# State-space loop: distances 4 to 7 of tiles 2 to 6 computed in the tile's own step beside two units taken first, and the skip term of tiles 1 to 7 formed on ScalarE

## What was changed

- `filler` gives step 2 six units and step 4 five, and shifts the places: steps 3 to 5 use places 0 to 4, step 6 places 0, 1, 2, 3 and 5.
- In steps 2 to 6 TensorE and ScalarE take the units of places 0 and 1 at the start of the step, before the transposes of what is left at the chunk ends (`left_at_chunk_end`); place 1 used to stand behind the projections (in step 6, which has none, behind `chunk_updates`).
- Step t leaves distances 4 to 7 of tile t+1 to the next step for tiles 2 to 6 (before: 6 and 7). In that step VectorE does distance 4, the multiplication of the first unit, distances 5 to 7, and the multiplication of the second unit.
- The skip term of tiles 1 to 7 is written by ScalarE in eight scalings of 128x128, ahead of its copies of the transposed states; VectorE adds the distance 0 term to it with one operation more, and its eight skip operations of each tile fall away.
- From step 2 on, the transposes of the feed-forward input and their copy follow the last input projection.
- In step 6 VectorE does the multiplication of the last unit ahead of distances 6 and 7 of tile 7. Semaphores of two sums are joined into one.

```diff
 def filler():
-    places = {t: range(1, 6) for t in (2, 3, 5, 6)}
-    places[4] = places[7] = range(6)
+    places = {t: (0, 1, 2, 3, 4) for t in (3, 4, 5)}
+    places[2] = places[7] = range(6)
+    places[6] = (0, 1, 2, 3, 5)
...
+    def first_pairs(t):
+        return 3 if 2 <= t < NT - 1 else FIRST_PAIRS
...
     def tensor(pe):
...
         def step(t, q, more, more2):
             if more2:
                 input_transposed(t + 2)
-            if not more:
+            if t >= 2:
                 shared(t, 0)
+            if 2 <= t < NT - 1:
+                shared(t, 1)
             left_at_chunk_end(t)
-            if more:
-                shared(t, 0)
             chunk_updates(t)
             if more2:
                 pe.wait_ge(s_u, 4 * t + 2)
                 projection_in(t + 2, 0)
                 projection_in(t + 2, 1)
-            shared(t, 1)
+            if not more:
+                shared(t, 1)
             states_transposed(t)
             shared(t, 2)
             from_states(t)
...
-            ffn_input_transposed(t)
+            if t < 2:
+                ffn_input_transposed(t)
             if more2:
                 pe.wait_ge(s_pos, t + 3)
                 projection_in(t + 2, 3)
+            if t >= 2:
+                ffn_input_transposed(t)
             router(t)
...
     def scalar(act):
...
+        def skips(t, q):
+            act.wait_ge(s_xc, t + 1)
...
+            for m in range(MC):
+                nc.scalar.activation(y[q][:, m, :], xc[q][:, m, :], ACT.Identity,
+                                     scale=chan[:, m, 6:7]).then_inc(s_skip, 1)
...
-            shared(t, 1)
+            if not more:
+                shared(t, 1)
+            if more:
+                skips(t + 1, 1 - q)
             states_transposed(t)
             shared(t, 2)
...
     def vector(dve):
...
-                    chain(t, nc.vector.tensor_tensor(four(y[q], 0), four(v[0], 0), weight(0), ALU.mult))
+                    if t == 0:
+                        chain(t, nc.vector.tensor_tensor(four(y[q], 0), four(v[0], 0), weight(0), ALU.mult))
+                    else:
+                        chain(t, nc.vector.tensor_tensor(four(tmp, 0), four(v[0], 0), weight(0), ALU.mult))
+                        dve.wait_ge(s_skip, MC * t)
+                        chain(t, nc.vector.tensor_tensor(y[q][:], y[q][:], tmp[:], ALU.add))
...
         def step(t, q, more, more2):
+            f = first_pairs(t)
+            if 2 <= t < NT - 1:
+                inside_chunks(t, q, [f + 1])
+                shared(t, 0)
+                f += 1
             if 0 < t < NT - 1:
-                inside_chunks(t, q, range(FIRST_PAIRS + 1, Q))
-            if t > 0:
-                skip(t, q)
+                inside_chunks(t, q, range(f + 1, Q))
+            done["chain"] = 0
+            if 2 <= t < NT - 1:
+                shared(t, 1)
             offset_added(t)
             if more:
                 softplus(t + 1)
-            shared(t, 0)
+            if not more:
+                shared(t, 0)
             states(t, q)
             if more:
                 running_sums(t + 1, 1 - q)
-            shared(t, 1)
+            if not more:
+                shared(t, 1)
...
             ffn_input(t)
+            shared(t, 5)
             if more and not more2:
                 inside_chunks(t + 1, 1 - q, range(FIRST_PAIRS + 1, Q))
-            shared(t, 5)
```

More of the change, by code:

```diff
@@ L874, in state_space @@
     s_xc = sem("B_xc")
+    s_skip = sem("B_skip")
     s_pr_mm = sem("B_pr_mm")
@@ L909, in state_space @@
     s_y = sem("B_y")
-    s_ysum = sem("B_ysum")
     s_mean = sem("B_mean")
@@ L913, in state_space @@
     s_sq = sem("B_sq")
-    s_sqsum = sem("B_sqsum")
+    s_sum = sem("B_group_sum")
     s_vcol = sem("B_vcol")
@@ L991, in state_space, with chains @@
     N_W = 16 * 4
-    OWN_F, OWN_C, OWN_B = 2 * MC + 3, 2 * Q - 1 + MC, 2 * (Q - 2) + 3
+    OWN_F, OWN_B = 2 * MC + 3, 2 * (Q - 2) + 3
+    def chains(t):
+        return 2 * Q * t + (MC - 1 if t > 0 else 0)
     def gpsimd(pool):
@@ L1056, in last_products @@
         def last_products(t, q):
-            chunk_products(t, q, range(FIRST_PAIRS, Q))
+            chunk_products(t, q, range(first_pairs(t), Q))
         def step(t, q, more, more2):
@@ L1068, in step @@
                     rsqrt(0, t + 3)
-                chunk_products(t + 1, 1 - q, range(FIRST_PAIRS))
+                chunk_products(t + 1, 1 - q, range(first_pairs(t + 1)))
             rsqrt(1, t)
@@ L1242, in mean @@
             if t in SUMMED:
-                pe.wait_ge(s_ysum, 2 * SUMMED.index(t) + 2)
+                pe.wait_ge(s_sum, 4 * SUMMED.index(t) + 2)
                 of = ysum
@@ L1262, in output @@
             if t in SUMMED:
-                pe.wait_ge(s_sqsum, 2 * SUMMED.index(t) + 2)
+                pe.wait_ge(s_sum, 4 * SUMMED.index(t) + 4)
                 of = sqsum
@@ L1405, in projections_in @@
                                          ACT.Silu).then_inc(s_xz, 1)
+        def skips(t, q):
+            act.wait_ge(s_xc, t + 1)
+            if t == 1:
+                act.wait_ge(a.s_z3, NT)
+            else:
+                act.wait_ge(s_out, t - 1)
+            for m in range(MC):
+                nc.scalar.activation(y[q][:, m, :], xc[q][:, m, :], ACT.Identity,
+                                     scale=chan[:, m, 6:7]).then_inc(s_skip, 1)
         def convolved(t, q):
@@ L1504, in step @@
                 input_transposed(t + 2)
-            if not more:
+            if t >= 2:
                 shared(t, 0)
+            if 2 <= t < NT - 1:
+                shared(t, 1)
             left_at_chunk_end(t)
-            if more:
-                shared(t, 0)
             chunk_updates(t)
             if more2:
-                act.wait_ge(s_chain, OWN_C * (t + 1))
+                act.wait_ge(s_chain, chains(t + 1))
                 projections_in(t + 2, q, [0, 1])
-            shared(t, 1)
+            if not more:
+                shared(t, 1)
+            if more:
+                skips(t + 1, 1 - q)
             states_transposed(t)
@@ L1568, in chain @@
             done["chain"] += len(instructions)
-            dve.wait_ge(s_chain, OWN_C * t + done["chain"])
+            dve.wait_ge(s_chain, chains(t) + done["chain"])
         def back(t, *instructions):
@@ L1704, in gated, with groups_summed @@
                 dve.wait_ge(s_y, t + 1)
-                groups_summed(t, st[:, 0:4, 0:P], y[q], s_ysum)
-        def groups_summed(t, room, of, s_sum):
-            n = 2 * SUMMED.index(t)
+                groups_summed(4 * SUMMED.index(t), st[:, 0:4, 0:P], y[q])
+        def groups_summed(n, room, of):
             nc.vector.tensor_tensor(room, of[:, 0:4, :], of[:, 4:8, :], ALU.add).then_inc(s_sum, 1)
@@ L1715, in squares_summed @@
                 dve.wait_ge(s_sq, t + 1)
-                groups_summed(t, st[:, 4:8, 0:P], sq, s_sqsum)
+                groups_summed(4 * SUMMED.index(t) + 2, st[:, 4:8, 0:P], sq)
         def centred(t, q):
@@ L1803, in step @@
             centred(t, q)
+            f = first_pairs(t + 1)
             if more:
@@ L1807, in step @@
             if more:
-                inside_chunks(t + 1, 1 - q, range(3, FIRST_PAIRS - 1))
+                inside_chunks(t + 1, 1 - q, range(3, f - 1))
             shared(t, 4)
             if more:
-                inside_chunks(t + 1, 1 - q, [FIRST_PAIRS - 1])
+                inside_chunks(t + 1, 1 - q, range(max(3, f - 1), f))
             variance(t)
             if more:
-                inside_chunks(t + 1, 1 - q, [FIRST_PAIRS], ["moved"])
+                inside_chunks(t + 1, 1 - q, [f], ["moved"])
             output(t)
             if more:
-                inside_chunks(t + 1, 1 - q, [FIRST_PAIRS], ["summed"])
+                inside_chunks(t + 1, 1 - q, [f], ["summed"])
             ffn_input(t)
+            shared(t, 5)
             if more and not more2:
                 inside_chunks(t + 1, 1 - q, range(FIRST_PAIRS + 1, Q))
-            shared(t, 5)
         def last():
```

## What the kernel has to compute

```python
proj = xc @ W_xproj                      # xc: convolved input after silu
dt = softplus(dt_raw @ W_dt + b_dt)
decay = exp(A * dt_cum)
def step(state, inp):
    x_t, dt_t, dec_t, B_t, C_t = inp
    state = state * dec_t[..., None] + (dt_t * x_t)[..., None] * B_t[:, None, None, :]
    y_t = jnp.einsum('bhdn,bn->bhd', state, C_t)
    return (state, y_t)
...
y = y + xh * D_skip[None, None, :, None]     # the skip term; xh is xc by heads
y = y.reshape(b, L, D_INNER) * silu(z)
y = (y - mu) * rsqrt(var + LN_EPS) * ln_g + ln_b
return y @ W_out
...
shared = vmap(lambda w1, w3, w2: swiglu(flat, w1, w3, w2))(sw1, sw3, sw2)
```

## The kernel as it stood

| | before |
|---|---|
| median of 3 runs | 1494.71 us (1494.54 to 1495.18) |
| the profiled execution's own time | 1496.75 us |
| its span in the profile | 1495.0 us |
| TensorE matmuls busy | 1422.0 us (95%) |
| VectorE busy | 707.9 us (47%) |
| ScalarE busy | 385.8 us (26%) |
| GpSimd busy | 266.9 us (18%) |

### One profiled run, no edit

The page is one execution under the profiler, slowest core; times in us unless marked ns, Lnnn a source line. Parts: engine busy times, 40 slices in busy tenths (PEclk is TensorE's granted clock), DMA queues, the critical chain, the costliest instruction groups (busy, mean ns, idle before and its releaser), DMA issues. The chain is left out here.

```text
span 1495.0 us, 20871 instructions
## 1 busy us (share of the span) xinstructions
PE 1422.0 (95%) x8112; PEld 1063.7 (71%) x8112; DVE 707.9 (47%) x1470; ACT 385.8 (26%) x812; POOL 266.9 (18%) x379
## 2 busy tenths in 40 slices
PE   8899999998798999999989989999999999999998
PEld 4556665676677878777776768567868878778776
DVE  0245544549988887678767336511112121121124
ACT  1111221265545544444531210001111111111110
POOL 2011111214244151313324002310000000000003
PEclk9999999999697999999999999999999999999999
DMA  9733327400100122221232349655577577686734
GB/s 368 270 143 113 113 113 279 158 1 1 43 8 1 43 71 64 71 65 50 86 121 77 92 176 339 220 205 214 216 269 288 194 291 258 225 290 229 257 124 161
DMA packets 129888, 235.73 MB, mean 158 GB/s; under 512 B 8203, under 2 KB 40971, under 8 KB 125206
## 3 DMA queue, kind: packets, MB, share of 16 engines
q1 hardware_dynamic: 121846, 214.21, 40.0%
q0 software_dynamic: 4864, 15.21, 2.9%
q10 hardware_dynamic: 3104, 5.31, 1.0%
HBM read 217.34 MB, written 18.94 MB: 158 GB/s over the span
## 5 line engine op out<-in xcount | busy, mean ns | idle before, releaser
L2346 PEld LDWEIGHTS psC<-C_hTs,C_w 128*128 128x128 f32 x1536 | 209.3, 190 | 6.7 <-issue 6.7
L2346 PE MATMUL psC<-C_hTs,C_w 128*128 128x160 f32 x1536 | 212.1, 300 | 0.0
L2552 DVE TENSOR_TENSOR C_hTs<-C_sl,psC 128x160 f32<-128x160 f32 x128 | 41.1, 321 | 209.8 <-ACT C_sl L2422 209.8
L2354 PE MATMUL psC<-C_w,C_hTs 128*128 128x512 f32 x256 | 114.1, 598 | 0.9 <-DVE C_hTs L2552 0.8
L1100 PE MATMUL psAB<-arena,w_in_a 128*128 128x128 f32 x768 | 109.1, 279 | 1.4 <-ACT arena L1473 1.2
L2422 ACT ACTIVATE C_sl<-psC 128x160 f32<-128x160 f32 x128 | 38.9, 304 | 266.0 <-PE psC L2346 193.9
L2275 POOL DMA_INDIRECT C_gathered<-expert_rows,C_slot_i x16 | 16.7, 1046 | 478.6 <-DMA expert_rows<-C_gathered 474.0
L1100 PEld LDWEIGHTS psAB<-arena,w_in_a 128*128 128x128 f32 x768 | 97.7, 194 | 4.8 <-ACT arena L1473 2.2
L341 PEld LDWEIGHTS psAB<-arena 128*128 128x128 f32 x768 | 88.1, 192 | 14.0 <-issue 7.1
L341 PE MATMUL psAB<-arena 128*128 128x128 f32 x768 | 92.6, 278 | 2.1 <-ACT arena L522 1.4
L2354 PEld LDWEIGHTS psC<-C_w,C_hTs 128*128 128x128 f32 x256 | 47.3, 190 | 55.6 <-issue 54.6
(11 more groups left out here) (283 smaller groups left out, 2351.7 us busy)
## 6 DMA issues: line engine op xcount, KB each, us to landing
C_w<-in_ew SPq DMA_DIRECT2D x48, 1024.0 KB, 9.4
C_w<-in_ew SPq DMA_DIRECT2D x16, 2048.0 KB, 10.8
arena<-in_sw SPq DMA_DIRECT2D x96, 256.0 KB, 3.4
arena<-in_ctxT SPq DMA_DIRECT2D x16, 1024.0 KB, 7.0
arena<-in_ctx SPq DMA_DIRECT2D x16, 1024.0 KB, 7.0
w_in_a<-in_ew SPq DMA_DIRECT2D x16, 1024.0 KB, 7.2
C_w<-in_sw SPq DMA_DIRECT2D x8, 1024.0 KB, 15.8
C_w<-in_sw SPq DMA_DIRECT2D x3, 2048.0 KB, 13.2
```

The source lines that it names most:

```text
L2346: mm = nc.tensor.matmul(ps[:, 2 + m % 3, a * CAP:(a + 1) * CAP], w_of(q, a, k, m), xsT[q][:, k, :], start=(k == 0), stop=(k == KD - 1))
L2354: mm = nc.tensor.matmul(ps[:, 5 + q, :], eT[q][:, m, 0:P], w2[q][:, m, :], start=(m == 0), stop=(m == MH - 1))
L2552: nc.vector.tensor_tensor(eT[q][:, m, :], sl[m % 2][:, 0:CAP], ps[:, 2 + m % 3, CAP:2 * CAP], ALU.mult).then_inc(s_e, 1)
```

## Expected

The prediction took TensorE as the limit where the change acts. It summed 6 us (steps 0 and 1), 6 (steps 2 to 5) and 6 (step 6), less 2 (step 7), to 16 us slower: 1511 us, between 1500 and 1521.

## Measured

Change in run time: +2.4%.

The changed kernel took 1530.26 us (median of 4 runs, 1530.12 to 1531.74) against 1494.95 us before: 1.0237 times the time, 95% interval 1.022 to 1.0255, so 35.3 us slower. The profiled executions, with spans of 1528.6 and 1495.0 us, differ by 33.6 us.

The account below looks back on a forecast made before the run.

Parts of the forecast that it names:

- the missing unit behind the mean: Step 6: 0.5 us of waiting for the missing unit, part of the 6 us forecast for that step.
- 6 us were forecast for steps 0 and 1: Steps 0 and 1, without units to hide anything: 3 us slower in each, from the scalings and the extra operation.
- 6 for steps 2 to 5: Steps 2 to 5: 1.5 us slower a step, from back-to-back units and the router's input copy, less a wait that goes.
- 4 for steps 6 and 7: Step 6 was to lose 6 us; step 7 was to win 2 us by its first wait going.
- the scalings ahead of ScalarE's copies of the states: Step 1: TensorE already waits 2.28 us for these copies; eight operations of the scalings' shape ahead of them take 2.44 us.
- VectorE's second operation at distance 0: Steps 0 and 1: this extra operation, 1.22 us, stands ahead of the centring that TensorE waits for next.
- the second of two back-to-back units: Steps 2 to 5: down product waits for the silu and multiplication of the unit just finished, 0.93 us as in step 7.
- the router's wait for the copy of its input: Steps 2 to 5: the copy of the feed-forward input lies open ahead of the router, about 1.2 us by estimate.
- the wait of 0.77 us that was to go: Steps 2 to 5: a wait of some 0.7 us was to go, set against the new waits there.
- the open state recurrence: Step 6: twelve state operations and the copies ahead stand open, about 7 us of waiting where 1.42 us stood.
- The wait of 1.69 us at the start of step 7: Start of step 7: this wait goes, since that multiplication now comes first; 2 us won in the sum.
- The strongest way to the other side: New waits hidden, 1.5 us won in each of steps 2 to 5 and 1.69 in step 7: about 1487 us; faster 0.06.

## Review

### Why the prediction came out too low

The cause of the 35 us: the change takes work off VectorE where TensorE was already busy for 97% of the time (62.66 of 64.60 us in step 2 of the state-space loop), and moves work so that TensorE waits in steps 0, 1 and 6, where there is least to hide a wait. Steps 0 and 1 hold no units (pieces of the shared experts' products that fill TensorE's time), and step 6 no input projections. Steps 0 and 1 lost 13.6 us, step 6 lost 13.4, step 5 lost 5.5, steps 2 to 4 together 3.7, and step 7 gained 2.3. Of the 33.8 us in the traces 22.6 are idle time of TensorE and 11.3 the same matmuls at the lower clock.

That the kernel would be slower was right, and so was the ground for it, that with TensorE so busy there was nothing to win. With only the skip term moved to ScalarE the kernel took 1510.71 us, although VectorE had eight operations fewer per tile.

The forecast was 16 us, 1511 us with a range up to 1521, all of it idle time, and it was mis-sized in two terms.

The first is what every term left out, TensorE's clock. The prediction priced all matmuls at the speed they had. The granted clock fell from 0.82 to 0.74 in step 0 and from 0.98 to 0.90 in step 6, as means over the step of the two levels of 1.2 and 2.4 GHz, and the matmuls of these steps took 4.8 and 4.0 us longer; with 1.0 in step 1, the fall in step 5 and the gain in step 7 it makes 11.3 us. With matmuls of no use put into the waits of steps 0, 1 and 6 the kernel took 1520.52 instead of 1530.26 us: steps 0 and 1 shortened by 11.3 us, and the products from the states of step 0 took 3.79 instead of 7.09 us. In step 6 the clock rose to 1.00 and the output product took 7.03 instead of 9.33 us, but the added matmuls were longer than the waits and used the gain up. The Trainium skill, "TensorE: Matmul & The Clock Gate", section "What's actually happening", says that "the default state is throttled, and activity releases the throttle"; the traces agree in steps 0, 1 and 6, where filled waits kept the clock up. In step 5 they don't show it as clearly: the clock fell to 0.95 in the changed kernel, and with the same waits, 2.29 us the longest, it stayed at 1.00 in the kernel with filled waits elsewhere.

The second is the empty place in step 6, where a unit was taken from between the mean of the layer's normalisation and the output product. The prediction gave "0.5 us for the missing unit behind the mean", a size with no row behind it; it measured 5.19 us of waiting ahead of the output product. A unit of 5.2 us (793.51 to 798.68 us in the timeline before) had hidden VectorE's distance 0, distance 1 and centring there; without it they stand open. With step 6 put back into the old order, but that place still empty, the kernel took 1523.25 us and the wait was still 5.20 us. With the skip operations back on VectorE, and so no second operation at distance 0, the wait was 4.39 us; with that second operation but the unit in its place, the output product followed the unit without a wait. So the empty place makes the wait, and the added operation is about 0.8 us of it.

Of the idle time 6 us were forecast for steps 0 and 1 and 7.8 measured, 6 for steps 2 to 5 and 5.4 measured, 4 for steps 6 and 7 and 9.4 measured. In steps 0 and 1 the scalings ahead of ScalarE's copies of the states were put at 2.4 us and held TensorE up by 2.6 and 2.3 us more than before; with the scalings behind the copies these waits were gone and the kernel took 1522.10 us. VectorE's second operation at distance 0 was put at 1.2 us a step; the waits for the centring grew by 1.9. In steps 2 to 4 the second of two back-to-back units was put at 0.93 us and waited 1.00, the router's wait for the copy of its input was put at 1.2 and measured 0.73, and the wait of 0.77 us that was to go is gone. In step 5 the second unit waited 2.29 us, as its down product also needs VectorE to add earlier sums to the residual; no term had this, so the near total for steps 2 to 5 is in part luck. In step 6 the open state recurrence was put at about 7 us and measured 7.77; a wait of 1.73 us that went and the 1.00 us between the back-to-back units, neither in the sum, leave 0.7 us less. The wait of 1.69 us at the start of step 7 went, down to 0.26.

The strongest way to the other side, new waits hidden and 1.5 us won per step, had no part in it. Its nearest relative is that the two parts of the change depend on each other: with the skip operations put back on VectorE and the new order kept, the kernel took 1534.13 us (1525.75 to 1535.28), not clearly more or less than with both. In its trace steps 0 and 1 gained 14.3 us and steps 2 to 7 lost 17.9, 8.4 of it idle time and the rest slower matmuls. In the changed kernel the state recurrence ends just when TensorE asks for it in steps 2 to 5; with the skip operations ahead of it TensorE waits, 2.26 us in step 3. So the skip move spares steps 2 to 6 a wait under the new order, and its price is paid in steps 0 and 1.

Left open is what sets the short falls of the clock inside the well-filled steps.

### What to carry to other kernels

Where one engine is busy for 97% of a stretch, relieving another has next to nothing to win, and the question for every move is which wait it opens, step by step; here the steps that lack the filling work decided. Price each new wait with the matmuls behind it at the lower clock as well: here half as much again (11.3 us on 22.6). A unit taken away from a place can cost what it hid there, here all of its 5.2 us, so list what it hid before moving it.

### What was unexpected of the hardware

Matmuls that compute nothing useful made the kernel 9.7 us faster: in steps 0 and 1, where they kept TensorE's clock up through waits of 2.39 to 4.58 us, the gain was 11.3 us. And short falls of the clock move about between kernels without any change near them. The same matmuls of step 5 took 68.33 us in the changed kernel and 64.95 us with matmuls added in steps 0, 1 and 6, behind the same waits; those of step 3 took 64.97 us in the changed kernel and 66.67 us with these additions.
